# Gathered token tiles in four pieces, turned in 32x32 blocks on VectorE, in an attention and expert kernel

## The diff under test

The indirect gathers fetch 512 B pieces: four indirect DMAs for a tile, one for each quarter of the 512 columns, with row numbers (`gather_row`) permuted so that piece q of a token lies in the partition quarter that the block transpose needs. VectorE transposes the tile in 32x32 blocks (`v_.transpose`) into `x_blocks` in SBUF; ScalarE's cast and VectorE's subtraction read it from there through rearranged views. The order of contraction rows that comes out is matched by loading w1 in groups of 32 rows. TensorE's transposes of gathered tiles are gone. The steps of `turns` move from 3, 5, ... 13 to 5, 7, ... 15, and from 4, 7, 10, 13 to 6, 9, 12, 15. The four tiles of the first block are gathered one by one in the last three slots of attention instead of together in the last but one.

```diff
@@ turns
-                return dict(zip(range(3, FT, 2), tiles))
+                return dict(zip(range(5, FT, 2), tiles))
-                return dict(zip(range(4, FT, 3), [(i, 0) for i in range(BLOCKS[0])]))
+                return dict(zip(range(6, FT, 3), [(i, 0) for i in range(BLOCKS[0])]))
@@ unit_source
-                return w1[e, i * P:(i + 1) * P, c * D:(c + 1) * D]
+                return w1[e].rearrange("(q t d) f -> t q d f", q=QUADS, t=DT)[i, :, :, c * D:(c + 1) * D]
@@ gpsimd
-            def first_gathers():
+            def first_gather(i):
                 pool.wait_ge(S["gather_rows_ready"], 1)
...
-                for i in range(BLOCKS[0]):
-                    pool.indirect_dma_start(y[:, i, :], None, xn_dram[:, :],
-                                            bass.IndirectOffsetOnAxis(ap=gather_row[:, COLUMN[0] + i:COLUMN[0] + i + 1], axis=0),
-                                            bounds_check=TOKENS - 1, oob_is_err=False).then_inc(first_gathered[i], 16)
+                for q in range(QUADS):
+                    pool.indirect_dma_start(y[:, i, q * P:(q + 1) * P], None, xn_pieces,
+                                            bass.IndirectOffsetOnAxis(ap=gather_row[:, COLUMN[0] + i, q:q + 1], axis=0),
+                                            bounds_check=QUADS * TOKENS - 1, oob_is_err=False).then_inc(first_gathered[i], 16)
             for u in range(ATTN_UNITS):
                 g, i = u // GROUPS, u % GROUPS
                 if u > 0:
                     head_scales(u - 1)
+                    if u == ATTN_UNITS - 2:
+                        first_gather(1)
+                    if u == ATTN_UNITS - 1:
+                        first_gather(3)
...
+                if u == ATTN_UNITS - 3:
+                    first_gather(0)
                 if u == ATTN_UNITS - 2:
-                    first_gathers()
+                    first_gather(2)
@@ scalar, turned_high
-                a.copy(xT_hi[j][:, :, i * P:(i + 1) * P],
-                       xt_bank[(FIRST[j] + i) % 2][:, :].rearrange("p (t c) -> p t c", t=DT)).then_inc(S["xT_hi_made"], 1)
+                a.copy(token_cols(xT_hi[j], i), by_k_tile(x_blocks)).then_inc(S["xT_hi_made"], 1)
@@ vector
-                v_.tensor_scalar(gather_row[:, :], slot_rec[:, :, 0], float(TOKENS - 1), None, ALU.min).then_inc(S["gather_rows_ready"], 1)
+                step(v_.tensor_scalar(gather_base[:, :], slot_rec[:, :, 0], float(TOKENS - 1), float(QUADS), ALU.min, ALU.mult))
+                for q in range(QUADS):
+                    for i in range(QUADS):
+                        last = v_.tensor_scalar(gather_row[q * 32:(q + 1) * 32, :, i], gather_base[i * 32:(i + 1) * 32, :],
+                                                float(q), None, ALU.add)
+                last.then_inc(S["gather_rows_ready"], 1)
+
+            def turn_gathered(m, j, i):
+                slot = (FIRST[j] + i) % 2
+                uses = m // SLOT_TILES * (SLOT_TILES // 2) + (FIRST[j] + i) // 2 + 1 - BLOCKS[0] // 2
+                dve.wait_ge(x_gathered[slot], 16 * QUADS * uses)
+                wait(dve, ("xT_lo_made", m))
+                v_.transpose(x_blocks[:, :], xg[:, slot, :]).then_inc(S["x_turned"], 1)
+                dve.wait_ge(S["x_turned"], m + 1)
...
+            turn_first(0)
             turned_low(0, 0, 0)
             mean_square(ATTN_UNITS - 1)
+            turn_first(1)
             turned_low(1, 0, 1)
...
                         if f in turn:
                             i, nj = turn[f]
+                            turn_gathered(SLOT_TILES * e + SLOT_TILES * (nj == 0) + FIRST[nj] + i, nj, i)
                             turned_low(SLOT_TILES * e + SLOT_TILES * (nj == 0) + FIRST[nj] + i, nj, i)
@@ tensor
-            def turn_gathered(m, uses, j, i):
-                slot = (FIRST[j] + i) % 2
-                wait(pe, (x_gathered[slot], 16 * (uses - BLOCKS[0] // 2)), ("xT_lo_made", m - 1))
-                turn(xt_bank[slot], xg[:, slot, :], DT).then_inc(S["x_turned"], 1)
...
-                        if f in turn_here:
-                            i, nj = turn_here[f]
...
```

More of the change, by code:

```diff
@@ L49 @@
 FCHUNKS = FT // FPC
+QUADS = P // 32
 BLOCKS = [4, 1, 1, 4]
@@ L73, in build @@
     table = nc.dram_tensor("slot_table", (EXPERTS * CAP, REC), F32, kind="Internal").ap()
+    xn_pieces = xn_dram.rearrange("t (q c) -> (t q) c", q=QUADS)
     x_rows = x.rearrange("b n d -> (b n) d")
@@ L91, in build @@
         slot_rec = sb("slot_rec", [P, SLOT_TILES, REC])
-        gather_row = sb("gather_row", [P, SLOT_TILES], I32)
+        gather_base = sb("gather_base", [P, SLOT_TILES])
+        gather_row = sb("gather_row", [P, SLOT_TILES, QUADS], I32)
         add_row = sb("add_row", [P, SLOT_TILES], I32)
@@ L205, in build @@
         y = esb("y", [P, max(BLOCKS), D])
+        x_blocks = esb("x_blocks", [P, D])
         experts_only.close()
@@ L301, in unit_source @@
             if i < FPC:
-                return w1[e, i * P:(i + 1) * P, c * D:(c + 1) * D]
+                return w1[e].rearrange("(q t d) f -> t q d f", q=QUADS, t=DT)[i, :, :, c * D:(c + 1) * D]
             first = (c * FPC + i % FPC) * P
-            return w2[e, first:first + P, :]
+            return w2[e, first:first + P, :].rearrange("(q d) n -> q d n", q=QUADS)
         def decay_cols(table_row):
@@ L311, in by_chunk, with token_cols, by_k_tile @@
             return ap.rearrange("p (c s) -> p c s", c=TPG)
+        def token_cols(xT, i):
+            return xT[:, :, i * P:(i + 1) * P].rearrange("p t (q c) -> p t q c", q=QUADS)
+        def by_k_tile(blocks):
+            return blocks[:, :].rearrange("p (q t c) -> p t q c", q=QUADS, t=DT)
         @block.sync
@@ L524, in head_scales @@
                 g_.tensor_tensor(head_scale[:, :], mean_sq[:, :], minus_half[:, :], ALU.pow).then_inc(S["head_scale_ready"], 1)
-            def first_gathers():
+            def first_gather(i):
                 pool.wait_ge(S["gather_rows_ready"], 1)
-                for s in xn_stored:
-                    pool.wait_ge(s, 16 * SUPERS)
-                for i in range(BLOCKS[0]):
-                    pool.indirect_dma_start(y[:, i, :], None, xn_dram[:, :],
-                                            bass.IndirectOffsetOnAxis(ap=gather_row[:, COLUMN[0] + i:COLUMN[0] + i + 1], axis=0),
-                                            bounds_check=TOKENS - 1, oob_is_err=False).then_inc(first_gathered[i], 16)
+                if i == 0:
+                    for s in xn_stored:
+                        pool.wait_ge(s, 16 * SUPERS)
+                for q in range(QUADS):
+                    pool.indirect_dma_start(y[:, i, q * P:(q + 1) * P], None, xn_pieces,
+                                            bass.IndirectOffsetOnAxis(ap=gather_row[:, COLUMN[0] + i, q:q + 1], axis=0),
+                                            bounds_check=QUADS * TOKENS - 1, oob_is_err=False).then_inc(first_gathered[i], 16)
             for u in range(ATTN_UNITS):
@@ L563, in gather @@
                         wait(pool, ("x_turned", SLOT_TILES * e + nth - 1))
-                    pool.indirect_dma_start(xg[:, nth % 2, :], None, xn_dram[:, :],
-                                            bass.IndirectOffsetOnAxis(ap=gather_row[:, col:col + 1], axis=0),
-                                            bounds_check=TOKENS - 1, oob_is_err=False).then_inc(x_gathered[nth % 2], 16)
+                    for q in range(QUADS):
+                        pool.indirect_dma_start(xg[:, nth % 2, q * P:(q + 1) * P], None, xn_pieces,
+                                                bass.IndirectOffsetOnAxis(ap=gather_row[:, col, q:q + 1], axis=0),
+                                                bounds_check=QUADS * TOKENS - 1, oob_is_err=False).then_inc(x_gathered[nth % 2], 16)
             def scatter(e, j):
@@ L940, in gather_rows, with turn_first @@
                 dve.wait_ge(S["rec_loaded"], 32 * (e + 1))
-                v_.tensor_scalar(gather_row[:, :], slot_rec[:, :, 0], float(TOKENS - 1), None, ALU.min).then_inc(S["gather_rows_ready"], 1)
+                step(v_.tensor_scalar(gather_base[:, :], slot_rec[:, :, 0], float(TOKENS - 1), float(QUADS), ALU.min, ALU.mult))
+                for q in range(QUADS):
+                    for i in range(QUADS):
[9 more added lines that the diff above has]
+                dve.wait_ge(S["x_turned"], m + 1)
+            def turn_first(i):
+                dve.wait_ge(first_gathered[i], 16 * QUADS)
+                wait(dve, ("xT_lo_made", i))
+                v_.transpose(x_blocks[:, :], y[:, i, :]).then_inc(S["x_turned"], 1)
+                dve.wait_ge(S["x_turned"], i + 1)
             def turned_low(m, j, i):
                 dve.wait_ge(S["xT_hi_made"], m + 1)
-                part = slice(i * P, (i + 1) * P)
-                v_.tensor_tensor(xT_lo[j][:, :, part], xt_bank[(FIRST[j] + i) % 2][:, :].rearrange("p (t c) -> p t c", t=DT),
```

(17 more changed lines are left out.)

## The computation

```python
xn = layernorm(x)                                    # x: 4 x 1024 x 512, float32
out = x + attention(xn) + moe(xn)

def attention(xn):                                   # chunked linear attention, 16 heads of 32
    q, k, v = silu(xn @ Wq), silu(xn @ Wk), silu(xn @ Wv)
    o = lightning_attn(q, k, v, log_decay)           # chunks of 128, S = exp(ld) * S + k v^T
    return group_rmsnorm(o * sigmoid(xn @ Wg1 @ Wg2)) * norm_w @ Wo

def moe(xn):                                         # 8 experts, top 2, capacity 1280 slots each
    probs = softmax(xn @ Wg); gate, idx = top_k(probs, 2)
    for e in range(8):
        rows = xn[tokens of expert e]                # 1280 x 512
        y = relu(rows @ w1[e]) @ w2[e]               # 512 -> 2048 -> 512
        out[those tokens] += gate * y
```

## The kernel as it stood

| | before |
|---|---|
| time, median of 3 | 2138.87 us (2136.01 to 2139.21) |
| the profiled execution | 2135.27 us, span 2133.5 us |
| TensorE products (PE) busy | 2061.2 us, 97% of the span |
| VectorE (DVE) busy | 826.1 us, 39% |
| ScalarE (ACT) busy | 549.3 us, 26% |
| GpSimd (POOL) busy | 481.7 us, 23% |
| granted TensorE clock | 0.991 of full speed |
| DMA packets, of them software queue | 83961, 20400 |
| gathers of a tile (L564) | 76, median 3.5 us from issue to landing |

### One profiled run, no edit

The page is one execution under the profiler, slowest core; times in us unless marked ns, Lnnn a source line. Parts: engine busy times, 40 slices in busy tenths (PEclk is TensorE's granted clock), DMA queues, the critical chain, the costliest instruction groups (busy, mean ns, idle before and its releaser), DMA issues.

```text
span 2133.5 us, 27452 instructions
## 1 busy us (share of the span) xinstructions
PE 2061.2 (97%) x11288; PEld 1691.5 (79%) x11288; DVE 826.1 (39%) x1582; ACT 549.3 (26%) x985; POOL 481.7 (23%) x371
## 2 busy tenths in 40 slices
PE   5899999999989999999999999999999999999997
PEld 3677787778778888888888888888888888888886
DVE  4666676667563123223312422321242124223211
ACT  4223222332232123212312312321231123123211
POOL 2544454435430202021120211102020102111011
PEclk9899999999999999999999999999999999999999
DMA  4320212012142214133321512422151215124021
GB/s 145 88 81 21 81 61 81 27 65 91 42 141 88 41 45 117 58 70 73 116 45 45 161 29 63 116 61 40 50 141 31 47 40 163 27 65 114 20 31 20
DMA packets 83961, 151.34 MB, mean 71 GB/s; under 512 B 16768, under 2 KB 16768, under 8 KB 83824
## 3 DMA queue, kind: packets, MB, share of 16 engines
q1 hardware_dynamic: 63424, 105.65, 14.9%
q0 software_dynamic: 20400, 43.74, 11.3%
HBM read 109.82 MB, written 39.53 MB: 70 GB/s over the span
## 4 chain that ended last, share of the span: by engine, by line
PE 88%; DVE 5%; DMA 2%; issue 2%; ACT 1%; POOL 1%; another core or an unknown queue 1%; SPq 0%; POOLq 0%; DVEq 0%; ACTq 0%
PE bank L1092 45%; PE bank L1359 32%; PE bank L1099 2%; PE bank L1215 2%; PE bank L1399 2%; PE bank L1182 1%; DVE xnT_lo L810 1%; PE bank L1141 1%; PE bank L1204 1%; PE bank L1198 1%; DVE turned L913 0%; DVE gated L911 0%; DVE stats L793 0%; ACT oT_hi L676 0%
## 5 line engine op out<-in xcount | busy, mean ns | idle before, releaser
L1044 DVE SCALAR_TENSOR_TENSOR h_lo<-bank,h_hi 128x512 fp32r<-128x512 f32 x256 | 176.9, 691 | 788.9 <-ACT h_hi L750 781.9
L1092 PE MATMUL bank<-xT_hi,w_hi 128*128 128x512 f32 x1024 | 406.6, 397 | 1.1 <-issue 1.0
L1359 PE MATMUL bank<-w_hi,h_hi 128*128 128x512 f32 x1024 | 398.6, 389 | 1.6 <-DVE h_lo L1044 1.6
L1092 PE MATMUL bank<-xT_hi,w_lo 128*128 128x512 f32 x1024 | 399.5, 390 | 0.0
L1359 PE MATMUL bank<-w_hi,h_lo 128*128 128x512 f32 x1024 | 398.7, 389 | 0.0
L1092 PE MATMUL bank<-xT_lo,w_hi 128*128 128x512 f32 x1024 | 398.5, 389 | 0.0
L1359 PE MATMUL bank<-w_lo,h_hi 128*128 128x512 f32 x1024 | 398.4, 389 | 0.0
L750 ACT ACTIVATE h_hi<-bank 128x512 fp32r<-128x512 f32 x256 | 153.1, 598 | 820.0 <-PE bank L1092 806.8
L577 POOL DMA_INDIRECT out_rows<-y,add_row x80 | 128.2, 1603 | 777.5 <-ACT y L743 706.7
L1359 PEld LDWEIGHTS bank<-w_hi,h_hi 128*128 128x128 f32 x1024 | 192.2, 188 | 42.4 <-DVE h_lo L1044 2.5
L1092 PEld LDWEIGHTS bank<-xT_hi,w_lo 128*128 128x128 f32 x1024 | 192.2, 188 | 41.7
(11 more groups left out here) (185 smaller groups left out, 2382.8 us busy)
## 6 DMA issues: line engine op xcount, KB each, us to landing
raw_weights<-in_L_ffn_w SPq DMA_DIRECT2D x256, 256.0 KB, 4.2
x_in<-in_L_attn_x SPq DMA_DIRECT2D x32, 256.0 KB, 3.1
xn_rows<-xn SPq DMA_DIRECT2D x32, 256.0 KB, 2.4
x_res<-in_L_attn_x SPq DMA_DIRECT2D x32, 256.0 KB, 4.4
out_rows<-y_attn SPq DMA_DIRECT2D x32, 256.0 KB
out_rows<-y,add_row POOLq DMA_INDIRECT x80, 6.0
gathered<-xn_rows,gather_row POOLq DMA_INDIRECT x76, 3.5
attn_raw<-in_L_attn_Wq SPq DMA_DIRECT2D x4, 256.0 KB, 8.0
```

The costliest lines, as they stand in the source:

```text
L1044: v_.scalar_tensor_tensor(h_lo[f % 2][:, 0:n * P], h_bank[f % 2][:, 0:n * P], 0.0, h_hi[f % 2][:, 0:n * P].bitcast(F32), ALU.max, ALU.subt ...
L1092: last = mm(dest, at(left[l], t), at_r(right[r], t), start=(i == 0), stop=(i == n - 1))
L1359: last = mm(y_bank[i][:, :], hx[f % 2][:, part], wx[c][:, f % FPC, :], start=(f == 0 and l == 0), stop=(f == FT - 1 and l == 2))
```

## On the chip

Change in run time: -0.28%.

The changed kernel takes 2131.72 us (median of 11 runs, 2130.30 to 2135.74) against 2136.64 us before (11 runs beside them): ratio 0.9972, 95% interval 0.9962 to 0.9981. It is about 5 us faster, under a fifth of the 28 us that were forecast (38 less 10), and outside the forecast range of 2100 to 2126 us.

A forecast was written before the change was run, and what follows sets the result against it. TensorE, busy 97% of the span, was taken to bound the kernel. From 2138.9 us, 38 us of turned tiles were taken off and 10 us added at the end of attention: 2111 us, range 2100 to 2126 us.

The forecast's parts named there:

- A turned tile costs TensorE 0.48 us, 80 of them 38 us, all on the path.: 76 turned tiles in the expert stage and 4 ahead of it leave TensorE, at 0.48 us each: 38 us removed.
- In the expert stage the turn fits into VectorE's order and the pieces into GpSimd's.: Expert stage: a turn holds VectorE 2.1 us of 5.44 us, gathers GpSimd 5.2 us of 10.9 us; off the path.
- The strongest way to slower: Expert stage: VectorE's turns run late and TensorE waits about 1 us at each of 76: 2187 us; slower 0.06.
- The end of attention costs 10 us: End of attention: twelve more gather issues, 15.8 us of GpSimd, less 5.87 us idle, end attention 10 us later.
- The weight loads keep their 2 KB rows and should keep their time.: Weight loads: with their rows still 2 KB they should take as long as before, so nothing was added.

## Looking back

### Why the forecast of the gain was right and that of its price was wrong

The main cause of the measured outcome, 2131.7 us against 2136.6 us before: the 38 us that TensorE wins are nearly all spent again, 18.2 us at the end of attention, 9 to 11 us on weight loads in the first expert and 4.5 us in a longer drain at the very end. Between the first and the last h_lo (an operation of VectorE that comes once in each step of a main block) the changed kernel wins 27.5 us; with the gathers whole again and w1 loaded in blocks of 128 rows it wins 38.2 us. The 10.7 us between them are put down to the weight loads, which alone gave 9.1 us of time. 38.2 - 18.2 - 10.7 - 4.5 leaves 4.8 us; the two profiled spans differ by 4.7 us. The kernel with both put back, in which the turns on VectorE are all that is left of the change, took 2105.6 us against 2137.8 us before (the work is the same, but its values are not paired rightly).

- *A turned tile costs TensorE 0.48 us, 80 of them 38 us, all on the path.* Right. In the kernel with only the turns moved, 38.2 us are won from the first to the last h_lo, with 76 turns, 0.50 us each.
- *In the expert stage the turn fits into VectorE's order and the pieces into GpSimd's.* Right. After 700 us TensorE waits for neither, and from step 9 of the first expert on 24 products take 5.44 us, with a turn among them or not.
- *The strongest way to slower: TensorE waits about 1 us at each turn.* It did not happen. A relative of it did where the turns were still on TensorE: the kernel before with w1 loaded in groups of 32 rows took 2176.4 us against 2137.3 us, with 18.7 us of TensorE waiting for gathered tiles.
- *The end of attention costs 10 us, from twelve more issues less the idle time ahead of the last head scale.* This step failed too: it was 18.2 us by the first h_lo, and the path was another. GpSimd's list did cost about what was said, 10.6 us, but what it delayed was the head scale of the last slot but one. With the first four tiles gathered whole, 7.4 us of these went (6.6 us at the first h_lo), and with the row numbers made by one operation instead of seventeen, 2.3 us more (2.9 us at the first h_lo). The last head scale bounds nothing in the changed kernel: it is ready 5.7 us before VectorE comes to it. What the sum left out is VectorE. It counted VectorE's turns only for the expert stage, where they are hidden. Between attention and experts there is one `x_blocks` tile, so each of the four turns goes through transpose, ScalarE's cast and subtraction in series, with 0.75 us of VectorE idle in each: about 2.1 us where the subtraction alone took 0.7 us. The stretch with the four turns takes 15.7 to 16.0 us in all six kernels that turn on VectorE and 9.9 us before. These 5.9 us and 1.7 us behind them are the rest. With every gather whole 8.6 us remained, and in that kernel TensorE waits 7.2 us for the low part of the turned tiles. No run takes away the one-by-one turns themselves.
- *The weight loads keep their 2 KB rows and should keep their time.* This step failed outright. It was put at nothing and cost 9 to 11 us. The rows are still 2 KB, but a view in four groups of rows that lie apart puts a load on four DMA engines: a DMA share of 0.26 at 101 GB/s in a window with only w1 loads, and 12 fewer packets for each of 128 loads. Of the first expert's 32 loads only eight are issued ahead, at 522 us; the others follow from 638 us on, while later experts have sixteen issued before their first step. So ScalarE, which works in order, holds its cast of h back behind a weight cast that waits for DMA. TensorE waits 8.1 us for one h_lo, and from 650 to 655 us, behind that wait, its granted clock was 0.50. With w1 loaded in blocks of 128 rows the changed kernel took 2122.6 us instead of 2131.7 us.
- *Nothing was forecast behind the last product.* This term was put at nothing too, and was 4.5 us. GpSimd's last drain takes 7.17 us in every kernel with 304 gathers in the expert stage and 2.76 us in those with 76. With every gather whole the stretch from the last h_lo to the end fell from 22.7 to 18.0 us. What the drain does in that time stays open.
- TensorE's clock was not in the sum either. From 600 to 650 us the mean granted clock was 0.81, against 1.00 before. Most of this lies beside the path, where TensorE would have waited for GpSimd and VectorE anyway. On it are the 1.7 us between the last head scale and the first h_lo, with a granted clock of 0.51 from 625 to 630 us, and a part of the loss in the first expert. No run here takes this part by itself.

Placing the pieces over three slots was worth having: with all sixteen pieces of the first four tiles in one place the kernel took 2141.0 us, 1.0013 of the time before where the change as made has 0.9972.

### What to carry to other kernels

Work taken off the bound engine shows its full price where the kernel changes stages, since there the other engines' orders are on the path and little is loaded ahead. So walk the handover line by line for each engine that gets new work, and count small operations, serial handoffs and the drain at the end as well as the large terms. When a load's view is rearranged, look at the size of its slowest dimension (once groups that lie one behind another are taken as one) and not only at the length of its rows, and check the packet count and DMA share. A slow load also delays the gathers that run beside it.

### What the runs showed of the hardware that was not expected

- A 256 KB load of 128 rows of 2 KB, viewed as 4 x 32 rows out of separate places, runs at 101 GB/s with a DMA share of 0.26. The same view over 128 rows that lie together (w2) cost no packets: 63424 on the hardware queue, with it and without. In the kernel before, the window from 630 to 635 us, with plain loads, has 379 GB/s.
- Such loads, put alone into the kernel before, raise the median time to landing of an indirect gather from 3.5 to 5.7 us.
- GpSimd's last drain takes one of two values, 2.763 or 7.173 us, in eight profiles; the longer one goes with 304 indirect gathers in the expert stage, the shorter with 76. Whether it is a step or grows with their number was not tried.
- An indirect DMA on GpSimd takes 1.0 us and 0.3 us to the next whether it moves 128 pieces of 512 B or of 2 KB, so four pieces cost four times as much of GpSimd's time.
